# Moving a per-head product from GpSimd to VectorE and reordering the last combination in a graph-attention kernel

## What was changed

Three things change. VectorE makes the product `Wt` of each head itself, between `joined` and `high`, and GpSimd only issues its pieces of `S8`. The loads of the adjacency wait until the last part of W_seq has landed. The combination of `x1` with `total_of` comes in two groups of eight blocks between the earlier products, each followed by the statistics of the half that is then final; the product A11_22 is no longer added into `total_of` but straight into `x1` in 16 combinations of 256 columns, which TensorE waits for before A12_22; `last_part` takes the statistics of the other half only, and aggregates both.

```diff
--- before.py
+++ after.py
@@ -189,6 +189,8 @@
 
         def quarter(t, i, j):
             return t[:, HB * i:HB * (i + 1), HD * j:HD * (j + 1)]
+
+        two_stats = Nm[:, :, :].rearrange("p b c -> p (b c)")[:, 0:12 * NB].rearrange("p (b c s) -> p b c s", b=NB, c=2)
 
         hid = seq[:, :, :, :].rearrange("p b h c -> p b (h c)")[:, :, 0:D]
         x1 = hid
@@ -258,7 +260,6 @@
         first_masked = sem("first_masked")
         built = sem("built")
         weighted_ok = sem("weighted_ok")
-        ahead_ok = sem("ahead_ok")
         steep_ok = sem("steep_ok")
         high_ok = sem("high_ok")
         first_vals = sem("first_vals")
@@ -316,6 +317,8 @@
         less_ok = sem("less_ok")
         most_ok = sem("most_ok")
         all_ok = sem("all_ok")
+        mid_ok = sem("mid_ok")
+        early_stat = sem("early_stat")
         norm_ok = sem("norm_ok")
         o_ok = sem("o_ok")
         out_done = [sem(f"out_done{k}") for k in range(2)]
@@ -374,6 +377,7 @@
                     sp.wait_ge(near_ok, free_at(b))
                 sp.dma_start(stage(b), near_v[b]).then_inc(adj_in[b], 16)
 
+            sp.wait_ge(w_in[KB - 1], 16)
             load_near(0)
             load_near(1)
             load_x(sp, 4)
@@ -491,20 +495,14 @@
                     pool.wait_ge(s_both, 16 * n)
                 pool.dma_start(S8[:, b, at], side[b][:, at], accum_op=ALU.add).then_inc(s_both, 16)
 
-            def weighted(h):
-
-                pool.wait_ge(vals_ok, h + 1)
-                pool.tensor_tensor(Wt[:, :, :, :], seq[:, :, h:h + 1, :].broadcast_to((P, NB, 2, C)),
-                                   vv[:, :, :, h:h + 1].rearrange("p k b o -> p b k o").broadcast_to((P, NB, 2, C)),
-                                   ALU.mult).then_inc(ahead_ok, 1)
-
             pool.wait_ge(near_ok, NB)
             for n in range(FRONT_PIECES):
                 piece(n)
             pool.wait_ge(seq_mm, NB)
             pool.memset(S8[:, NB - 1, :].bitcast(fp32), 0.0).then_inc(s_zero, 1)
             for h in range(2, H):
-                weighted(h)
+                if h > 2:
+                    pool.wait_ge(vals_ok, h)
                 for n in range(PER_HEAD):
                     piece(FRONT_PIECES + PER_HEAD * (h - 2) + n)
                 if h == 2:
@@ -959,7 +957,8 @@
 
                 dve.wait_ge(vals_ok, heads + 1)
                 joined(slot, heads - 1)
-                dve.wait_ge(ahead_ok, h)
+                weighted(h + 1)
+                dve.wait_ge(weighted_ok, h + 3)
                 high(slot, heads)
                 scaled(h - 1, heads - 1)
                 rest(slot, heads)
@@ -1122,6 +1121,25 @@
                     part = quarter(total_of, i, j)[:, 2 * p:2 * p + 2, :]
                     dve.tensor_tensor(part, part, pair(m, p), op).then_inc(more_sum, 1)
 
+            def early_half(n):
+                return x1[:, out_block(n), 0:HD] if n < HB else x1[:, out_block(n), HD:D]
+
+            def late_half(n):
+                return x1[:, out_block(n), HD:D] if n < HB else x1[:, out_block(n), 0:HD]
+
+            def less_of(n):
+                return less_full[:, out_block(n):out_block(n) + 1]
+
+            def from_parts(n, sums):
+
+                b = out_block(n)
+                dve.wait_ge(more_sum, sums)
+                dve.wait_ge(less_ok, 1)
+                dve.scalar_tensor_tensor(x1[:, b, :], total_of[:, b, :], full[:, b:b + 1], x1[:, b, :],
+                                         ALU.mult, ALU.add).then_inc(most_ok, 1)
+                dve.wait_ge(most_ok, n + 1)
+                dve.bn_stats(two_stats[:, b, 0, :], early_half(n)).then_inc(early_stat, 1)
+
             dve.tensor_scalar(less_full[:, :], full[:, :], -1.0, None, ALU.mult).then_inc(less_ok, 1)
             for b in range(NB):
                 total(b)
@@ -1142,31 +1160,38 @@
             add_of(RAW11, 1, 1, 0, 2 * PAIRS, ALU.add, beside=1)
             mixed_of(A11_22, 3, r11, r22, ALU.subtract)
             add_of(RAW22, 1, 0, 0, 3 * PAIRS, ALU.add, beside=1)
+            for n in range(HB):
+                from_parts(n, 2 * PAIRS)
             mixed_of(A21_11, 4, r11, r12, ALU.add)
             add_of(A11_12, 0, 1, 0, 3 * PAIRS, ALU.add)
             add_of(A11_12, 0, 0, 0, 4 * PAIRS, ALU.subtract)
             mixed_of(A12_22, 5, r21, r22, ALU.add)
             difference(whole_left(A12_22), a12_, a22)
-            add_of(A11_22, 0, 0, 4 * PAIRS, 4 * PAIRS, ALU.subtract)
-            add_of(A11_22, 1, 1, PAIRS, 4 * PAIRS, ALU.subtract)
-            dve.wait_ge(more_sum, 6 * PAIRS)
-            dve.wait_ge(less_ok, 1)
-            for n in range(NB):
-                b = out_block(n)
-                dve.scalar_tensor_tensor(x1[:, b, :], total_of[:, b, :], full[:, b:b + 1], x1[:, b, :],
-                                         ALU.mult, ALU.add).then_inc(most_ok, 1)
+            for n in range(HB, NB):
+                from_parts(n, 4 * PAIRS)
+            dve.wait_ge(most_ok, NB)
+            for i in range(HB):
+                dve.wait_ge(m_done, PAIRS * A11_22 + i // 2 + 1)
+                for n in (i, HB + i):
+                    dve.scalar_tensor_tensor(late_half(n), place(A11_22, i), less_of(n), late_half(n),
+                                             ALU.mult, ALU.add).then_inc(mid_ok, 1)
+            dve.wait_ge(mid_ok, NB)
 
             def last_part(n):
 
                 b, m = out_block(n), A21_11 if n < HB else A12_22
-                i, j = n % HB, 1 if n < HB else 0
+                i, s = n % HB, (NB + n) % 4
                 dve.wait_ge(m_done, PAIRS * m + (i // 2 + 1 if i < HB - 1 or m == A21_11 else PAIRS + 1))
-                dve.wait_ge(most_ok, n + 1)
-                part = x1[:, b, HD * j:HD * (j + 1)]
-                dve.scalar_tensor_tensor(part, place(m, i), less_full[:, b:b + 1], part, ALU.mult, ALU.add)\
-                   .then_inc(all_ok, 1)
+                dve.scalar_tensor_tensor(late_half(n), place(m, i), less_of(n), late_half(n),
+                                         ALU.mult, ALU.add).then_inc(all_ok, 1)
                 dve.wait_ge(all_ok, n + 1)
-                stat(NB + n, x1[:, b, :])
+                dve.bn_stats(two_stats[:, b, 1, :], late_half(n)).then_inc(st_ok, 1)
+                dve.wait_ge(st_ok, NB + n + 1)
+                dve.wait_ge(early_stat, n + 1)
+                dve.wait_ge(mv_ok, NB + n)
+                dve.wait_ge(rstd_ok, NB + n - 3)
+                dve.wait_ge(shift_ok, NB + n - 3)
+                dve.bn_aggr(mv[:, s, :], two_stats[:, b, :, :].rearrange("p c s -> p (c s)")).then_inc(mv_ok, 1)
 
             def scale_out(n):
 
@@ -1460,7 +1485,7 @@
             seventh(A11_22)
             pe.wait_ge(more_sum, 4 * PAIRS)
             seventh(A21_11)
-            pe.wait_ge(more_sum, 6 * PAIRS)
+            pe.wait_ge(mid_ok, NB)
             seventh(A12_22)
```

## What the kernel has to compute

```python
def L0(x, adj, W_seq, a1, a2, W_out, b_out):          # N = 2048, D = 512, H = 16, DH = 32
    seq = (x @ W_seq).reshape(N, H, DH)
    score1 = jnp.einsum('nhd,d->hn', seq, a1)
    score2 = jnp.einsum('nhd,d->hn', seq, a2)
    scores = jax.nn.leaky_relu(score1[:, :, None] + score2[:, None, :], negative_slope=0.2)
    scores = scores + (1.0 - adj)[None, :, :] * MASK_VAL
    attn = jax.nn.softmax(scores, axis=-1)
    hidden = jnp.einsum('hij,jhd->ihd', attn, seq).reshape(N, D)
    return jax.nn.elu(hidden @ W_out + b_out)

def L1(x, Coefficient2, A):                            # called with adj for both
    adj = adjacent_mat((A + A.T) * 0.5)                # D^-1/2 (A + I) D^-1/2
    return (Coefficient2 @ adj) @ x

x = _layernorm(x + L0(x, adj, ...), axis=-1)
x = _layernorm(x + L1(x, adj, adj), axis=-1)
```

## The kernel as it stood

| | |
|---|---|
| median of 3 executions | 732.33 us (729.61 to 733.13) |
| profiled execution | 728.56 us, span 726.8 us |
| granted TensorE clock | 0.993 of full speed |
| busy share PE, VectorE, ScalarE, GpSimd | 97%, 79%, 66%, 23% |
| head loop, VectorE | busy in every slice from about 91 to 430 us |
| GpSimd, `Wt` product (line 497) | 14 times, 2.1 us each |
| VectorE, division (line 948) | 14 times, 0.94 us each |
| VectorE, last combination of a half row, 256 columns (line 1166) | 0.48 us |
| VectorE, statistics of a row of 512 (line 1044) | 0.69 us |
| TensorE, last product A12_22 | from 698.69 us for 14.14 us |

### Its profile

One profiled execution on the slowest core, in us unless ns is written; L12 is line 12 of the kernel. 1 busy time (PEld: TensorE's weight loads), 2 busy tenths in 40 slices (PEclk: granted clock), 3 DMA queues, 4 the chain that ended last, 5 costly groups with the idle time before them and its releaser, 6 DMA issues.

```text
span 726.8 us, 24584 instructions
## 1 busy us (share of the span) xinstructions
PE 704.3 (97%) x11156; PEld 559.9 (77%) x11156; DVE 573.3 (79%) x795; ACT 479.7 (66%) x383; POOL 169.4 (23%) x226
## 2 busy tenths in 40 slices
PE   8999998999999999999999999999999999999992
PEld 4444898999999999999999995444444445888881
DVE  3389999999999999999999993999421412764896
ACT  1477999999999999999999902787400100521124
POOL 4047145221232221222212001455200000000035
PEclk9999999999999999999999999999999999999997
DMA  9997464424443333443334021222000000000014
GB/s 301 418 406 229 25 85 73 71 47 58 60 75 69 55 60 52 69 76 55 62 52 61 4 76 44 59 73 58 1 1 0 1 1 0 2 1 1 2 59 174
DMA packets 24286, 54.81 MB, mean 75 GB/s; under 512 B 2580, under 2 KB 6964, under 8 KB 22008
## 3 DMA queue, kind: packets, MB, share of 16 engines
q1 hardware_dynamic: 18048, 46.41, 19.1%
q0 software_dynamic: 5040, 4.75, 11.2%
q10 hardware_dynamic: 1096, 2.11, 0.8%
HBM read 62.16 MB, written 4.46 MB: 92 GB/s over the span
## 4 chain that ended last, share of the span: by engine, by line
PE 87%; ACT 4%; DVE 4%; DMA 3%; issue 1%; POOL 0%; SPq 0%; DVEq 0%; ACTq 0%; POOLq 0%
PE pb L1347 19%; PE pb L1404 15%; PE pb L1288 13%; PE pb L1438 10%; PE pb L1374 8%; PE pb L1200 7%; PE pb L1353 3%; PE pb L1355 3%; PE pb L1332 3%; ACT big L557 3%; PE pb L1350 2%; DMA out<-room 2%; DMA S<-in_L_gnn_W_seq 1%; DVE seq L1156 1%; DVE big L786 1%
## 5 line engine op out<-in xcount | busy, mean ns | idle before, releaser
L557 ACT ACTIVATE big<-rows,bcol 128x2048 int8<-128x2048 f32 x177 | 336.8, 1995 | 1.1 <-DMA rows<-a_rows 1.1
L1347 PE MATMUL pb<-room,big 128*128 128x132 f16 x2532 | 170.0, 220 | 0.0
L1347 PEld LDWEIGHTS pb<-room,big 128*128 128x128 fp8e4 x2532 | 150.3, 97 | 0.0
L786 DVE TENSOR_TENSOR big<-big,adjT 128x512 uint32<-128x512 uint32 (+1 forms) x200 | 149.6, 794 | 0.0
L1288 PE MATMUL pb<-room,adjT 128*128 128x66 f16 x3376 | 111.3, 196 | 0.9 <-DVE room L827 0.9
L1404 PE MATMUL pb<-big,S 128*128 128x512 f16 x512 | 110.7, 379 | 0.0
L1288 PEld LDWEIGHTS pb<-room,adjT 128*128 128x128 fp8e4 x3376 | 109.5, 98 | 1.1 <-DVE room L827 1.1
L781 DVE TENSOR_SCALAR big<-rows,negb 128x2048 uint8<-128x2048 f32 x79 | 101.8, 1301 | 1.4 <-DMA rows<-a_first 1.4
L1404 PEld LDWEIGHTS pb<-big,S 128*128 128x128 fp8e4 x512 | 50.1, 98 | 60.7 <-issue 0.6
L1087 DVE TENSOR_TENSOR rows<-pb,rows 128x512 f32<-128x512 f32 x16 | 11.0, 690 | 75.6 <-PE pb L1404 75.6
L492 POOL DMA_DIRECT2D S<-in_adj x32 | 46.3, 1447 | 96.2 <-DMA S<-in_adj 95.5
(11 more groups left out here) (174 smaller groups left out, 1080.6 us busy)
## 6 DMA issues: line engine op xcount, KB each, us to landing
rows<-a_rows SPq DMA_DIRECT2D x60, 256.0 KB, 3.3
big<-in_adj_turned SPq DMA_DIRECT2D x11, 1024.0 KB, 12.5
S<-in_adj POOLq DMA_DIRECT2D x32, 128.0 KB, 5.7
room<-in_x SPq DMA_DIRECT2D x16, 256.0 KB, 2.6
out<-room SPq DMA_DIRECT2D x16, 256.0 KB, 2.0
seq<-in_x_turned SPq DMA_DIRECT2D x2, 1024.0 KB, 20.6
adjT<-in_adj_turned SPq DMA_DIRECT2D x2, 1024.0 KB, 16.2
S<-in_adj_turned SPq DMA_DIRECT2D x2, 1024.0 KB, 19.9
```

Of the source, the lines that this page charges most:

```text
L557: act.activation(masks[:, slot, t, :].bitcast(i8), rows[:, 1 - slot, :], ACT.Relu, bias=steepb[:, t, bass.ds(h, 1)], scale=STEEP).then_inc ...
L786: dve.tensor_tensor(m, m, adjT[:, t0:t1, :].bitcast(u32), ALU.bitwise_and).then_inc(masked, t1 - t0)
L1347: last = pe.matmul(bank[:, at:at + GC], mask.bitcast(fp8), vals[:, k, jb, 0:GC], start=False, stop=stop, skip_group_check=True)
```

## Expected

The prediction took VectorE, at about 23.25 us per head, to become the bound. Loop +8.8, front -2.3 and tail +4.3 us summed to +10.8 us, so 743 us, range 736.5 to 750.

## Timing with the edit

The edit cost 1.7% of the run time.

| | before | after |
|---|---|---|
| median | 731.59 us (729.61 to 733.13, 4 executions) | 742.54 us (742.08 to 745.79, 4 executions) |
| span of the profiled execution | 726.8 us | 743.8 us |
| VectorE busy | 573.3 us | 588.1 us |
| GpSimd busy | 169.4 us | 120.5 us |

The ratio is 1.0171, 95% interval 1.0144 to 1.0198: the change makes the kernel slower. The two medians differ by 10.95 us, the ratio says about 12.5 us. The profiled execution after is the slowest of its four (the spans of the others were 740.0, 740.4 and 740.7 us), so the difference of the two spans, 17.0 us, has to be taken apart by stages before it says anything.

The account below looks back on a forecast made before the run.

Parts of the forecast that it names:

- that step: Head loop: VectorE's added product makes it the bound, 14 x 0.8 = 11.4 us less 2.6 us, so +8.8 us.
- The deduction of 2.6 us: Head loop: slack taken off the 11.4 us, mostly an estimate for GpSimd no longer slowing VectorE in the first head.
- The front step: Start of kernel: holding the adjacency loads back lands the fourth part of W_seq 2 to 3 us sooner, -2.3 us.
- The tail step: End of kernel: VectorE's added work starts the last parts near 703.3 instead of 698.6 us, stores not shortened, +4.3 us.
- The rival that I named: Head loop: GpSimd's product had slowed VectorE by more than it costs, so about 727 us; chance of faster 0.05.

Follow-up runs that it names:

- the first experiments: Single parts of the change against the kernel before (729.97 us): the wait for W_seq alone 730.15 us, VectorE's product alone 738.66 us, the reordered tail alone 735.51 us.

## Afterwards

### Why the prediction was right in its sum, and which step was wrong

The forecast was 743 us, 10.8 us slower; measured were 742.54 us and a ratio of 1.0171 (1.0144 to 1.0198).

**The main cause is VectorE's queue in the head loop.** The forecast said that VectorE and TensorE were within 0.2 us of each other per head, so that any work added to VectorE comes out nearly whole. With VectorE's product as the only change the kernel took 738.66 us against 729.97 us, 8.7 us more, out of 13.5 us for product and tail together. The kernel after shows the mechanism: VectorE's head went from 22.26 to 23.26 us, TensorE needs masks every 22.43 us, and now waits for them nine times, 9.2 us in all, where before it waited once, 3.4 us. TensorE's first matmul on the masks of the first of these heads and of the last, before and then after:

```profile
110.95 0.18 PE L1275 MATMUL pb<-adjT 128*128 128x1 f16 x1 [3.40 <-DVE big L786]
424.97 0.17 PE L1275 MATMUL pb<-adjT 128*128 128x1 f16 x1
```

```profile
110.65 0.18 PE L1300 MATMUL pb<-adjT 128*128 128x1 f16 x1 [0.53 <-DVE big L784]
436.60 0.18 PE L1300 MATMUL pb<-adjT 128*128 128x1 f16 x1 [1.29 <-DVE big L784]
```

Between them lie 14 heads: 314.02 us before, 22.43 us each, and 325.95 us after, 23.28 us each, so TensorE now goes at VectorE's pace. ScalarE is not the bound: from 250 to 385 us of the kernel after it was idle for 4.9 of the 135 us, and VectorE for 0.8.

**The size of that step held.** It was put at 11.4 us for 14 heads at 0.8 us each (with the unrounded periods 0.82 us and 11.5 us), less 2.6 us, so 8.8 us. With VectorE's product alone the 14 heads took 11.7 us more and the stage 8.8 us more. The product pushes the next instruction back by 1.28 us and runs 14 times; the division gets back 0.29 us of it (0.98 to 0.69 us), as estimated. The deduction of 2.6 us is found too, but only part of it for the reason given. TensorE's wait for the loop's first masks fell from 3.4 to 0.5 us, that is 2.9 us. About 0.9 us of it is chance: in two kernels that leave GpSimd's product in place, the one with the wait for W_seq alone and one with a reordered tail, the wait was 2.5 us. What differs is GpSimd's fill of a buffer. In the kernel before it fell into VectorE's compare, which took 2.33 us; in these two, and in the whole change (fill at 98.48 us, compare at 97.10 us), it came behind the compare, which took 1.28 us. With the product left out on both engines and the fill inside the compare it fell only to 1.7 us. The rest, 1.7 to 2.0 us, is GpSimd's product beside VectorE's cuts, the reason that was given.

**The front step failed.** The forecast took 2.3 us off, on the reason that the adjacency loads held back the fourth part of W_seq, which ended at 12.1 us. With that one wait as the only change the kernel took 730.15 us against 729.97 us (ratio 0.9984 to 1.0020). The trace of the kernel before could have said so. SyncE's queue (q1) carries W_seq, 1.05 MB, and then the adjacency; ScalarE's (q10) carries the first loads of `x`. What had started by 10 us (packets, MB, share):

```profile
q1 hardware_dynamic: 543, 1.06, 30.6%
q10 hardware_dynamic: 530, 1.01, 28.4%
```

So up to 10 us the adjacency had moved next to nothing; by 12 us it was 0.6 MB. Nor was it bandwidth that W_seq lacked. For 1 us on its way all loads together moved 30 GB/s (last column), after 375 GB/s in the 1.75 us before, and with the wait for W_seq in place 54 GB/s:

```profile
5.75:6.75 1.00, 1.00 (x3) 0.48 (x2) 0.00 (x0) 0.00 (x0) 0.00 (x0) 1.00 0.69 30
```

What held the loads back there stays open; it is not what the change moves.

**The tail step held in mechanism and size.** It was put at +4.3 us, because the combinations with statistics make VectorE's queue longer and the stores behind keep their pace. With the tail as the only change the end of the kernel is 4.0 us longer by trace (5.5 us by the medians, 735.51 against 729.97 us, whose ratio is 1.0054 to 1.0107, at a mean granted clock of 0.986 against 0.990). The first of the last parts comes 4.13 us later, where the forecast had 4.7. The forecast also had TensorE wait before the last product. It does, 3.9 us, but that wait is a symptom in the traces: with the blocks it waits for moved ahead, the wait was gone and the last parts started at the same place (198.28 against 198.26 us from the start of the second layer). The times of the two kernels, 734.60 and 735.51 us, are 0.9 us apart by the medians and about 2.7 us by their ratios to the kernel before, so in other executions the wait may cost something.

**Behind the last parts the stores rule.** In the kernel after, the wait that ends each step is a store of about 2.0 us (start us, us):

```profile
724.05 0.82 ACT room L724
724.89 2.04 DMA out<-room
...
727.29 0.82 ACT room L724
728.13 2.06 DMA out<-room
```

From the first last part to the end it was 28.2 us before, and 28.0 us with the tail alone, although the change cut the statistics there from 0.69 to 0.43 us for each block. Work saved behind the point where the stores become the bound is worth nothing. The profiled execution after has 29.4 us there, and product and tail together 29.0 us: in both the first store (3.15 and 2.77 us) and the last two (3.19 and 2.53 us) were slow, where they took 2.0 to 2.4 us in the six other traces. Why this comes with both parts together stays open.

**The sum came out right partly by cancelling.** The parts that were measured give 8.7 us for the loop and 4 to 5.5 us for the tail, and 13.5 us together; the forecast had 13.1 us for the two and took 2.3 us off that weren't there. That the median of the whole change fell on the forecast all the same is luck. The 17.0 us between the two profiled spans are 2.6 us of clock in the front, 9.0 us in the heads and 5.4 us in the end, of which about 1.4 us are the slow stores. The ratio of 1.0171 is about 12.5 us on 731.6 us, the difference of the medians 10.95 us; what stays open is whether the whole change is 1 to 2 us below product and tail together by more than chance, since the two intervals overlap.

**The rival that I named didn't happen.** It was that GpSimd's product slowed VectorE by more than VectorE's own product costs. With the product left out on both engines, the gain in VectorE's time was 0.29 us in each of 13 heads and 1.8 us once in the first head, 5.6 us in all, against 14 products of 1.28 us, 17.9 us, that VectorE has to pay. The disturbance is real, and about a third of the price. The Trainium skill, page GPSIMD Engine Reference, section 1 Specifications, says that GpSimd's interfaces to the on-chip memory are shared with VectorE, with contention for VectorE instructions with two such inputs, or in a 2-port mode. The trace agrees for the first: beside GpSimd's product the division, with two inputs in it, took 0.98 us instead of 0.69, while the addition that reads one input from the matmul banks stayed at 0.71 us. The timeline of the kernel before, VectorE and then GpSimd:

```profile
203.61 0.71 DVE L940 TENSOR_TENSOR Nm<-pb,Nm 128x528 f32<-128x528 f32 x1
```

```profile
203.06 2.02 POOL L497 TENSOR_TENSOR Wt<-seq,vv 128x1056 f32<-128x1056 f32 x1 [11.84 <-DVE room L916]
```

### What to carry to other kernels

In a balanced pipeline ask which engine has room, not which is faster at the operation. VectorE makes this product in 1.25 us and GpSimd in 2.02 us, but in the steady loop GpSimd stood idle 10 to 13 us before each, and VectorE hardly ever (0.2 us in two heads); the faster engine cost 8.7 us. Compare the periods of the engines over one round of the loop, and price an added operation by what goes over the slowest period, plus what an end of contention gives back.

Before crediting a load with a gain from less company, add up the bytes that had moved when it landed. And when an engine waits, move the work that it waits for ahead, on paper or in a run, and look whether the end moves: without a wait of 3.9 us the end came 0.1 us sooner by trace here, and the kernel was 0.9 us faster by the medians.

### What the runs showed of the hardware

**The clock at the start moves this kernel's time by up to 3 us.** The first 42 matmuls of the projection took 18.29 us in the kernel before and in the one with the wait for W_seq alone, and 19.79 to 21.16 us in the six other traces, five of which have the same instructions there as the kernel before. The windows show TensorE's granted clock (last column but two); the kernel before, and then the whole change:

```profile
12.00:14.00 2.00, 1.84 (x5) 0.89 (x6) 1.66 (x2) 0.00 (x0) 1.63 (x1) 1.00 1.03 426
```

```profile
12.00:14.00 2.00, 2.00 (x3) 0.97 (x4) 1.95 (x2) 0.00 (x0) 1.92 (x2) 0.50 0.86 242
16.00:18.00 2.00, 2.00 (x4) 0.83 (x3) 1.97 (x3) 1.10 (x1) 2.00 (x2) 0.58 1.01 426
```

At 0.50 the clock is at the lower of its levels, 1.2 GHz. In the traces where it fell, TensorE had waited 2.1 to 2.5 us for the fourth part of W_seq; in the two where it stayed, 1.5 and 1.7 us. But the length of the wait alone doesn't decide. Ahead of the masks of head 1 TensorE waited 3.4 us in the kernel before and the clock stayed; with the wait for W_seq alone it waited 2.5 us and the clock fell, and the head took 23.94 instead of 22.43 us. The two kernels:

```profile
108.00:112.00 4.00, 1.05 (x33) 1.05 (x34) 4.00 (x6) 4.00 (x3) 4.00 (x1) 1.00 0.54 36
```

```profile
108.00:112.00 4.00, 2.55 (x48) 2.55 (x49) 4.00 (x7) 4.00 (x3) 4.00 (x1) 0.70 0.71 92
```

At the end it fell in all three traces in which TensorE waits 3.9 us before its last product: that product took 15.6 to 17.1 us, and 14.14 us in the kernel before. In these traces that is off the path that ends last. The 26 executions of the kernel before that ran beside the first experiments lie between 727.32 us, with a mean granted clock of 0.993, and 733.34 us, with 0.987, and most of their spread goes with that clock: by an estimate from the 26, 0.7 us for each 0.001. So a difference of two single traces says nothing here before the front has been taken out, and the 2.6 us by which the first event of the whole change came later (33.03 against 30.45 us) belong to the clock and not to the change.

**GpSimd's operations are slowed in turn.** Its product took 2.02 us in the steady loop and 3.33 us in the first head of the kernel before, where it started while the lengthened compare of VectorE was still running. In the kernel with the wait for W_seq alone it started behind the compare and took 2.04 us, although VectorE's cuts ran beside it and were slowed. The Trainium skill, page GPSIMD Engine Reference, section 3.1, has an addition of 2048 elements on GpSimd at 1.96 times VectorE's duration; here the ratio for the product of 1056 elements was 2.02 / 1.25 = 1.6.
